# A macaron transformer block in fp16 pairs: gates in three parts, x ahead of W2, new queue orders and PSUM banks

### What is the reference?

```python
x = x + 0.5 * ffn(layernorm(x))
x = x + attn(layernorm(x))
x = x + 0.5 * ffn(layernorm(x))
# ffn: two "mole" layers (128 -> 512 -> 128) with relu between
def mole(x, W, b, A, Bm, Rw):            # E = 3 experts, R = 8
    gates = softmax(einsum('bsd,de->bse', x, Rw))
    z = einsum('bsd,edr->ebsr', x, A)
    zg = z * transpose(gates, (2, 0, 1))[..., None]
    return x @ W + b + (1 / R) * einsum('ebsr,erh->bsh', zg, Bm)
# attn: 16 heads, q and k of 16, v of 8; phi(x) = [1, x/2, (x (x) x)/(4*sqrt(2))]
A = tril(phi(q) @ phi(k).T)
y = (A @ v) / (rowsum(A) + 1e-12)
out = y @ Wo
```

### What does the change do?

The gates chain is split into three functions: `gates` (up to the fp32 product), `zs_hi` (the two fp16 high copies) and `zs_lo` (the low one). In four of the nine rounds (round 1 of the first feed-forward; rounds 1, 2 and 4 of the second) ScalarE makes the high copies, from `zg`; in the others VectorE does, as before. The loads of x for items 2 and 3 are issued ahead of W2. The residuals of item 2 in the first feed-forward and of items 1 and 0 in the second go over ScalarE and GpSimd in place of VectorE. Which of ScalarE and VectorE takes a norm, a q copy or a v copy changes for several items. Every queue has a new order, and nearly all PSUM banks are new. The last item of the second feed-forward is now item 2. The diff, cut to its core:

```diff
+    def zs_both(self, r):
+
+        return self.zs_sb[:, r, 0:len(self.rounds[r]), :, :, 0:ER].rearrange("p i t k c -> p (i t) k c")[:, :, 0:3:2, :]
...
             rec = sm.rearrange("p i t -> p (i t)").unsqueeze(2)
-            e.tensor_tensor(zg, ze, rec.broadcast_to([P, n * ST, ER]), ALU.mult)
-            self.chain.after(e.tensor_tensor(zs[:, :, 0:3:2, :], ze.unsqueeze(2).broadcast_to([P, n * ST, 2, ER]),
-                                             rec.unsqueeze(3).broadcast_to([P, n * ST, 2, ER]), ALU.mult))
-            self.chain.wait(e)
+            e.tensor_tensor(zg, ze, rec.broadcast_to([P, n * ST, ER]), ALU.mult).then_inc(self.gated, 1)
+
+        def zs_hi(r):
+            n = len(self.rounds[r])
+            ze = self.ze[:, r, 0:n, :, :].rearrange("p i t c -> p (i t) c")
+            rec = self.sm[:, r, 0:n, :].rearrange("p i t -> p (i t)").unsqueeze(2).unsqueeze(3)
+            e.tensor_tensor(self.zs_both(r), ze.unsqueeze(2).broadcast_to([P, n * ST, 2, ER]),
+                            rec.broadcast_to([P, n * ST, 2, ER]), ALU.mult).then_inc(self.zs_hi, 1)
+
+        def zs_lo(r):
+            n = len(self.rounds[r])
+            zs = self.zs_sb[:, r, 0:n, :, :, 0:ER].rearrange("p i t k c -> p (i t) k c")
+            zg = self.zg[:, r, 0:n, :, :].rearrange("p i t c -> p (i t) c")
             e.tensor_tensor(zs[:, :, 1, :], zg, zs[:, :, 0, :], ALU.subtract).then_inc(self.zs, 1)
...
+        def zs_hi(r):
+            n = len(self.rounds[r])
+            zg = self.zg[:, r, 0:n, :, :].rearrange("p i t c -> p (i t) c")
+            e.activation(self.zs_both(r), zg.unsqueeze(2).broadcast_to([P, n * ST, 2, ER]), ACT.Copy).then_inc(self.zs_hi_act, 1)
+
...
         ff1 = FeedForward(nc, ctx, "ff1", m, [[(1, 0), (1, 1)], [(2, 0), (1, 2)], [(2, 1), (1, 3)], [(2, 3), (2, 2)]], {
-            "xT": [0, 1, 0, 0], "hidden": [[2, 4], [3, 1], [6, 1], [3, 0]],
-            "y": [5, 4, 5, 6], "gates": {0: 0}, "zsT1": [0, 5, 2, 7], "zsT2": [3, 2, 1, 2]})
+            "xT": [0, 1, 5, 2], "hidden": [[3, 4], [0, 1], [3, 1], [0, 2]],
+            "y": [6, 4, 5, 7], "gates": {0: 2}, "zsT1": [2, 6, 5, 5], "zsT2": [2, 7, 0, 1]})
...
             f1.mean_var(1)
+            dve.tensor_reduce(m.parity[:, :], m.ident32[:, :].rearrange("p (a e c) -> p e a c", a=4, e=2), AX.XY, ALU.add).then_inc(parity, 1)
             dve.wait_ge(first_there, 16)
             dve.tensor_scalar(m.arh[:, :], first_in[:, 0:ZW], WS * WS, None, ALU.mult).then_inc(ar_hi, 1)
             dve.wait_ge(ar_hi, 1)
             low_part(m.arl[:, :], m.arh[:, :], first_in[:, 0:ZW], WS * WS, ar_made)
-            dve.tensor_reduce(m.parity[:, :], m.ident32[:, :].rearrange("p (a e c) -> p e a c", a=4, e=2), AX.XY, ALU.add).then_inc(parity, 1)
             dve.wait_ge(w1_hi, 1)
             low_part(m.w1l[:, 0:256], m.w1h[:, 0:256], first_in[:, FW + 0:FW + 256], WS, w1_made)
             dve.wait_ge(ff1.rstd, 2)
             f1.norm(1)
             dve.wait_ge(ff1.xT_hi, 1)
             f1.xT_lo(0)
-            dve.wait_ge(b1_hi, 1)
-            low_part(m.b1s[LOW, :], m.b1s[LOW, :], stack1_in[LOW, :], row_scale[LOW, 0:1], b1_made)
+            dve.wait_ge(w1_made, 1)
+            low_part(m.w1l[:, 256:512], m.w1h[:, 256:512], first_in[:, FW + 256:FW + 512], WS, w1_made)
+            dve.wait_ge(x_in[2], 16)
+            f1.stats(2)
             dve.wait_ge(ff1.xT_hi, 2)
             f1.xT_lo(1)
-            low_part(m.w1l[:, 256:512], m.w1h[:, 256:512], first_in[:, FW + 256:FW + 512], WS, w1_made)
-            dve.wait_ge(ff1.z1_ps, 2)
-            f1.logits(0)
-            dve.wait_ge(x_in[2], 16)
-            f1.stats(2)
-            dve.wait_ge(ff1.exps, 1)
-            f1.gates(0)
             dve.wait_ge(ff1.stats, 3)
             f1.mean_var(2)
             dve.wait_ge(x_in[3], 16)
             f1.stats(3)
+            dve.wait_ge(ff1.z1_ps, 2)
+            f1.logits(0)
+            dve.wait_ge(ff1.stats, 4)
+            f1.mean_var(3)
+            dve.wait_ge(ff1.rstd, 3)
+            f1.shift(2)
+            dve.wait_ge(ff1.exps, 1)
+            f1.gates(0)
+            f1.zs_hi(0)
+            dve.wait_ge(ff1.zs_hi, 1)
+            f1.zs_lo(0)
+            low_part(m.b1s[LOW, :], m.b1s[LOW, :], stack1_in[LOW, :], row_scale[LOW, 0:1], b1_made)
+            dve.wait_ge(ff1.rstd, 4)
+            f1.norm(3)
             dve.wait_ge(w2_hi, 1)
             low_part(m.w2l[:, :, :], m.w2h[:, :, :], second_in[:, :, 0:YW], WS, w2_made)
-            dve.wait_ge(ff1.rstd, 3)
-            f1.norm(2)
-            dve.wait_ge(ff1.stats, 4)
-            f1.mean_var(3)
+            dve.wait_ge(ff1.xT_hi, 3)
+            f1.xT_lo(2)
             dve.wait_ge(ff1.h_hi, 1)
             f1.h_lo(0, 0)
             dve.wait_ge(ff1.h_hi, 2)
             f1.h_lo(0, 1)
-            dve.wait_ge(ff1.rstd, 4)
-            f1.shift(3)
             dve.wait_ge(ff1.h_hi, 3)
-            f1.h_lo(1, 1)
-            dve.wait_ge(ff1.xT_hi, 3)
-            f1.xT_lo(2)
-            dve.wait_ge(ff1.h_hi, 4)
             f1.h_lo(1, 0)
-            dve.wait_ge(ff1.z1_ps, 3)
-            f1.logits(1)
             dve.wait_ge(ff1.xT_hi, 4)
             f1.xT_lo(3)
+            dve.wait_ge(ff1.z2_ps, 1)
+            f1.logits(1)
+            f1.h_lo(1, 1)
             dve.wait_ge(ff1.exps, 2)
             f1.gates(1)
             dve.wait_ge(ff1.z2_ps, 2)
             f1.logits(2)
-            dve.wait_ge(b2_hi, 1)
+            dve.wait_ge(ff1.zs_hi_act, 1)
+            f1.zs_lo(1)
             low_part(m.b2s[LOW, :], m.b2s[LOW, :], stack2_in[LOW, :], row_scale[LOW, 1:2], b2_made)
             dve.wait_ge(ff1.exps, 3)
             f1.gates(2)
+            f1.zs_hi(2)
+            dve.wait_ge(ff1.zs_hi, 2)
+            f1.zs_lo(2)
...
             f1.mean_var(1)
+            dve.tensor_reduce(m.parity[:, :], m.ident32[:, :].rearrange("p (a e c) -> p e a c", a=4, e=2), AX.XY, ALU.add).then_inc(parity, 1)
             dve.wait_ge(first_there, 16)
             dve.tensor_scalar(m.arh[:, :], first_in[:, 0:ZW], WS * WS, None, ALU.mult).then_inc(ar_hi, 1)
             dve.wait_ge(ar_hi, 1)
             low_part(m.arl[:, :], m.arh[:, :], first_in[:, 0:ZW], WS * WS, ar_made)
-            dve.tensor_reduce(m.parity[:, :], m.ident32[:, :].rearrange("p (a e c) -> p e a c", a=4, e=2), AX.XY, ALU.add).then_inc(parity, 1)
             dve.wait_ge(w1_hi, 1)
             low_part(m.w1l[:, 0:256], m.w1h[:, 0:256], first_in[:, FW + 0:FW + 256], WS, w1_made)
             dve.wait_ge(ff1.rstd, 2)
             f1.norm(1)
             dve.wait_ge(ff1.xT_hi, 1)
             f1.xT_lo(0)
-            dve.wait_ge(b1_hi, 1)
-            low_part(m.b1s[LOW, :], m.b1s[LOW, :], stack1_in[LOW, :], row_scale[LOW, 0:1], b1_made)
+            dve.wait_ge(w1_made, 1)
+            low_part(m.w1l[:, 256:512], m.w1h[:, 256:512], first_in[:, FW + 256:FW + 512], WS, w1_made)
+            dve.wait_ge(x_in[2], 16)
+            f1.stats(2)
             dve.wait_ge(ff1.xT_hi, 2)
             f1.xT_lo(1)
-            low_part(m.w1l[:, 256:512], m.w1h[:, 256:512], first_in[:, FW + 256:FW + 512], WS, w1_made)
-            dve.wait_ge(ff1.z1_ps, 2)
-            f1.logits(0)
-            dve.wait_ge(x_in[2], 16)
-            f1.stats(2)
-            dve.wait_ge(ff1.exps, 1)
-            f1.gates(0)
             dve.wait_ge(ff1.stats, 3)
             f1.mean_var(2)
             dve.wait_ge(x_in[3], 16)
             f1.stats(3)
+            dve.wait_ge(ff1.z1_ps, 2)
+            f1.logits(0)
+            dve.wait_ge(ff1.stats, 4)
+            f1.mean_var(3)
+            dve.wait_ge(ff1.rstd, 3)
+            f1.shift(2)
+            dve.wait_ge(ff1.exps, 1)
+            f1.gates(0)
+            f1.zs_hi(0)
+            dve.wait_ge(ff1.zs_hi, 1)
+            f1.zs_lo(0)
+            low_part(m.b1s[LOW, :], m.b1s[LOW, :], stack1_in[LOW, :], row_scale[LOW, 0:1], b1_made)
+            dve.wait_ge(ff1.rstd, 4)
+            f1.norm(3)
             dve.wait_ge(w2_hi, 1)
             low_part(m.w2l[:, :, :], m.w2h[:, :, :], second_in[:, :, 0:YW], WS, w2_made)
-            dve.wait_ge(ff1.rstd, 3)
-            f1.norm(2)
-            dve.wait_ge(ff1.stats, 4)
-            f1.mean_var(3)
+            dve.wait_ge(ff1.xT_hi, 3)
+            f1.xT_lo(2)
             dve.wait_ge(ff1.h_hi, 1)
             f1.h_lo(0, 0)
             dve.wait_ge(ff1.h_hi, 2)
             f1.h_lo(0, 1)
-            dve.wait_ge(ff1.rstd, 4)
-            f1.shift(3)
             dve.wait_ge(ff1.h_hi, 3)
-            f1.h_lo(1, 1)
-            dve.wait_ge(ff1.xT_hi, 3)
-            f1.xT_lo(2)
-            dve.wait_ge(ff1.h_hi, 4)
             f1.h_lo(1, 0)
-            dve.wait_ge(ff1.z1_ps, 3)
-            f1.logits(1)
             dve.wait_ge(ff1.xT_hi, 4)
             f1.xT_lo(3)
+            dve.wait_ge(ff1.z2_ps, 1)
+            f1.logits(1)
+            f1.h_lo(1, 1)
             dve.wait_ge(ff1.exps, 2)
             f1.gates(1)
...
             a.q_rest(0, 1)
```

(263 more changed lines are left out.)

569 lines of the change are left out of this document (261 added, 308 removed).

### Where does the old version spend its time?

How to read it: one execution, slowest core, us unless ns; L and a number is a source line. 1 busy time by engine, 2 the same in 40 slices (tenths; PEclk the granted TensorE clock), 3 DMA queues, 4 the chain that set the end, 5 groups by cost and what they waited for, 6 DMA issues and landing times.

```text
span 87.4 us, 2647 instructions; the slowest of 8 cores (87.0 to 87.4 us)
## 1 busy us (share of the span) xinstructions
PE 76.9 (88%) x1051; PEld 56.3 (64%) x1051; DVE 70.0 (80%) x257; ACT 61.4 (70%) x120; POOL 36.5 (42%) x99
## 2 busy tenths in 40 slices
PE   4957899998999696879999999999999999999720
PEld 1325668976978552555588556666769799989510
DVE  4568999999998999968934878177689999879960
ACT  6857349765955999999999999979733664347200
POOL 4642035003423006989799884679911102000000
PEclk9999999999999999999999999999999999999997
DMA  1889200000000000000000000000000000020031
GB/s 32 126 245 294 112 4 7 0 0 0 0 0 11 0 0 0 4 7 0 0 0 7 0 0 7 0 7 4 0 0 7 0 0 0 0 67 0 0 120 60
DMA packets 1964, 2.46 MB, mean 28 GB/s; under 512 B 224, under 2 KB 1600, under 8 KB 1952
## 3 DMA queue, kind: packets, MB, share of 16 engines
q1 hardware_dynamic: 1952, 2.29, 9.6%
HBM read 1.77 MB, written 0.52 MB: 26 GB/s over the span
## 4 chain that ended last, share of the span: by engine, by line
PE 54%; DVE 25%; ACT 8%; DMA 5%; SPq 2%; issue 2%
PE ps L533 32%; PE ps L299 18%; DVE hl L249 5%; DMA stack_in<-inputs 5%; ACT G L499 4%; DVE ff_zs_sb L242 2%; ACT G_last L499 2%; PE ps L303 2%; DVE ff_zs_sb L239 2%; DVE ff_zg L238 2%; PE ps L322 2%; DVE ff_ze L230 1%; PE ps L608 1%; DVE ff_lg L218 1%; DVE awl L873 1%
## 5 line engine op out<-in xcount | busy, mean ns | idle before, releaser
L499 ACT ACTIVATE G<-ps 128x1024 f32<-128x1024 f32 x16 | 16.0, 1038 | 0.3 <-PE ps L533 0.2
L522 POOL TENSOR_SCALAR_AFFINE_SELECT G<-G 128x256 f32<-128x256 f32 x32 | 11.9, 406 | 3.1 <-ACT G L499 1.5
L522 POOL TENSOR_SCALAR_AFFINE_SELECT G_last<-G_last 128x256 f32<-128x256 f32 x32 | 11.8, 407 | 1.0 <-ACT G_last L499 0.9
L119 POOL TENSOR_TENSOR ff_rs<-ff_ve,neg_half 128x2 f32<-128x2 f32 x8 | 5.5, 692 | 15.0 <-DVE ff_ve L92 14.9
L275 ACT ACTIVATE hh<-ps 128x512 f16<-128x512 f32 x16 | 9.0, 595 | 3.5 <-PE ps L299 3.5
L249 DVE SCALAR_TENSOR_TENSOR hl<-ps,hh 128x512 f16<-128x512 f32 x16 | 10.5, 680 | 0.0
L299 PE MATMUL ps<-w2h,hh 128*128 128x155 f16 x64 | 10.3, 231 | 0.0
L299 PE MATMUL ps<-w2l,hh 128*128 128x155 f16 x64 | 10.3, 231 | 0.0
L533 PE MATMUL ps<-G,vf 128*32 128x256 f32 x128 | 10.0, 384 | 0.0
L499 ACT ACTIVATE G_last<-ps 128x1024 f32<-128x1024 f32 x8 | 8.1, 1046 | 0.6 <-PE ps L533 0.6
L299 PE MATMUL ps<-xh,w1h 128*128 128x256 f16 x32 | 7.7, 273 | 0.1
(11 more groups left out here) (135 smaller groups left out, 218.4 us busy)
## 6 DMA issues: line engine op xcount, KB each, us to landing
x_sb<-inputs SPq DMA_DIRECT2D x4, 128.0 KB, 3.6
out_x<-x_sb SPq DMA_DIRECT2D x4, 128.0 KB, 2.0
aw_in<-inputs SPq DMA_DIRECT2D x1, 384.0 KB, 5.8
second_in<-inputs SPq DMA_DIRECT2D x1, 320.0 KB, 5.1
stack_in<-inputs SPq DMA_DIRECT2D x1, 192.0 KB, 4.7
first_in<-inputs SPq DMA_DIRECT2D x1, 144.0 KB, 4.2
first_in<-inputs SPq DMA_DIRECT2D x1, 128.0 KB, 4.6
stack_in<-inputs SPq DMA_DIRECT2D x1, 48.0 KB, 5.4
```

The lines of the kernel that those rows point to most:

```text
L119: e.tensor_tensor(self.rs[:, s, :], self.ve[:, s, :], self.m.neg_half[:, :], ALU.pow).then_inc(self.rstd, 1)
L499: e.activation(self.squared(b, part, pair), self.score_pair(b, part, pair), ACT.Square, bias=1.0, scale=0.25 / (WS * WS)).then_inc(self.sq ...
L522: last = e.affine_select(out=g[:, k:k + 2, :], in_=g[:, k:k + 2, :], compare_op=ALU.is_ge, fill=0.0, base=0, pattern=[[0, 2], [1, P]], cha ...
```

### How fast was the old version?

| | before |
|---|---|
| median of 3 runs | 89.41 us (89.4 to 89.5) |
| profiled execution, its own time | 89.15 us |
| span of the slowest core (5) | 87.4 us (all cores 87.0 to 87.4) |
| TensorE (PE) busy | 76.9 us, 88% |
| VectorE (DVE) busy | 70.0 us, 80% |
| ScalarE (ACT) busy | 61.4 us, 70% |
| GpSimd (POOL) busy | 36.5 us, 42% |

### Did it help?

Slower: a run takes 1.3% more time than it did.

| | before | after |
|---|---|---|
| median | 89.41 us (89.03 to 89.5, 5 runs) | 90.43 us (90.33 to 90.64, 5 runs) |
| ratio to before | | 1.0133 (95% interval 1.0109 to 1.0158) |
| profiled execution, its own time | 89.15 us | 90.43 us |
| span of the slowest core | 87.4 us | 88.7 us |
| TensorE, VectorE, ScalarE, GpSimd busy | 76.9, 70.0, 61.4, 36.5 us | 78.6, 68.7, 64.1, 39.7 us |

A forecast was written before the change was run, and what follows sets the result against it. Bounds: VectorE from about 10 us to the first squares, ScalarE to 40 us, then TensorE until the last stage. Gains of 1.1 + 0.3 less 0.5 gave 0.9 us net, so 88.5 us, range 87.2 to 89.9.

The forecast's parts named there:

- Start: On VectorE up to the first squares: wait 0.3, one fp16 high copy 0.35 and one residual 0.42 us saved, nearly 1.1 us.
- the wait for the stack: VectorE's wait for the bias and adapter stack before the first gates: 0.27 us, counted as about 0.3 us gained.
- Projections ahead of the first scores: Item 1's projections before the first scores, where TensorE was said to wait 0.75 us for a square: 0.3 us gained.
- ScalarE's added copies: A y copy and one q copy put on ScalarE ahead of the squares: some 0.5 us lost.
- Later stages: Stages said to be TensorE's: a copy taken from VectorE brings nothing there.
- Tail: Last gates in series on VectorE to a residual at 84.61 us; one residual leaves, a handover is added: 0.
- The way named for the slow side: ScalarE's added copies move later squares and masks by 1.1 us, start's gain lost in waits: about 90.2 us; slower 0.28.

### Why was the prediction wrong?

**The main cause was not in it: TensorE's clock.** The new order gave TensorE two waits of 0.96 and 1.06 us between 32 and 35 us, and behind them the granted clock fell to half for about 3.4 us on some cores, which cost such a core 1.4 us. In five executions 11 of 40 cores fell, at least one each time (the four of the profiled one all behind these waits), and the slowest core sets the time: its median went from 87.7 to 88.7 us, while the slowest core without a fallen clock went only from 87.65 to 87.9 us. Within one execution of the changed kernel, from VectorE's first low part of a hidden layer to its last residual, the four cores with a fallen clock took 72.06 to 72.10 us and the four others 70.57 to 70.65; the kernel before took 70.78 to 70.83. With idle-filling products in the two waits alone the ratio to before fell from 1.0133 to 1.0062 and 6 of 72 cores still fell, the profiled one of them in the start, at 9 to 12 us. With such products at the start too, no core of 56 fell, and the kernel took 89.67 us beside 89.31 us of before, in place of 90.43 beside 89.41. So half to two thirds of the loss of 1.33% is the clock. The start's share in it is uncertain, since the kernel before has as much idle time there (TensorE works 2.63 of the 4 us from 5 to 9 us on core 0), and with only four products moved near 33 us it lost the clock of one core of eight there too. The prediction looked at TensorE's idle time only as time to be won or lost, and put what a hole does to the products behind it at nothing. The Trainium skill, "TensorE: Matmul & The Clock Gate", Part 1, says that a monitor of how busy the engine has been gates its clock to one of two rates, 1.2 or 2.4 GHz, and that it runs freely and does not restart with the kernel. The trace agrees on the two rates (1.00 and 0.50); that the same hole took the clock of cores 1, 2, 5 and 7 and not of 0, 3, 4 and 6 fits a monitor that stands elsewhere on each core, but no run here shows its state.

**Start: a gain of 1.1 us was forecast on VectorE (the wait for the stack, one high copy, one residual).** Right in direction, less than half in size. On core 0, where the clock stayed, the first square starts at 31.59 us, before at 32.04: 0.45 us. The gain lies wholly behind the first low part of a hidden layer (17.88 us from there to the first square in place of 18.43). Ahead of it, where the 0.3 us of the wait for the stack had been counted, the new order gained nothing: that low part starts at 13.71 us, before at 13.61.

**Projections ahead of the first scores: 0.3 us less waiting of TensorE.** This step failed outright. The wait of 0.75 us that it was read from is a weight load's at 35.27 us, behind the second group of scores, and not the gap that the moved products stood in. The products moved forward had been filling the gap between the first score groups; the first square takes its 1.0 us all the same, so the gap became an empty one. TensorE's wait there was 0.59 us before and 0.96 after on core 0, and behind it came the second wait of 1.06.

**ScalarE's added copies: 0.5 us lost.** They did not delay the first square: the scores that it squares end at 31.54 us on core 0 (31.15 + 0.39), and it starts at 31.59. So this cost did not appear at that place. What was lost came from TensorE's waits instead: TensorE is idle 1.67 us between 30 and 40 us before and 2.06 us after on core 0. Over 5 to 80 us it is idle 3.00 + 1.67 + 0.00 = 4.67 us before and 2.65 + 2.06 + 0.10 = 4.81 us after. TensorE sets the pace from 40 us on, so the 0.45 us won ahead of the squares were handed back, by 2.06 + 0.10 - 1.67 = 0.49 us more of idle time: the last low part of a hidden layer starts at 80.28 us after and 80.20 before.

**Later stages: "a copy taken from VectorE brings nothing there".** Wrong. The change also moved four high copies of the gates from VectorE to ScalarE. With those copies put back on VectorE (and TensorE's two waits filled in both kernels) it took 90.86 in place of 90.15 us. Two rounds of gates run back to back on VectorE at 75 to 77 us, and TensorE's transpose waits for a low copy at their end; the two high copies of 0.35 us stood in that chain. The split of the gates is worth 0.5 to 0.7 us in this order: 0.5 us in the stretch where the transpose waits, 0.7 us in the whole time. What it replaced in the order of before was not measured.

**Tail: no difference.** Nearly so: from the start of the last low part to the start of the last residual it is 4.24 us before and 4.08 after on core 0.

**The way named for the slow side gave 90.2 us, close to the measured 90.43, but by another mechanism.** It had every square 1.1 us later, "with a hole or two more of TensorE behind it". The holes came, but the squares were not later: the first was 0.45 us earlier. With the two waits filled, and the ScalarE work left as it was, the ratio to before fell from 1.0133 to 1.0062. That the number was close is luck.

What stays open is the 0.45 points that are left when no clock falls. They lie ahead of the first low part of a hidden layer: from there to the last residual the kernel with all idle-filling products takes 70.61 to 70.67 us, 0.2 less than before, so neither the order behind that point nor the added products cost anything there. But it reaches that point at 13.98 to 14.53 us on its eight cores, the kernel before at 13.60 to 13.83. Part of it is in this stretch itself: from the first low part of x^T to that point the changed kernel takes 6.52 to 6.53 us and before took 6.19 to 6.42. Another part is when x^T is there: its first low part starts at 7.41 to 7.52 us on the eight cores before, at 7.13 to 7.53 after, and at 7.50 to 8.08 in a kernel with the start of after and only the v projection moved at 34 us. It differs from execution to execution, and the slowest of eight cores counts. How much of it is the earlier loads of x, the order of VectorE's queue or the products added at the start was not told apart.

### What carries over to other kernels?

When an order of instructions is changed on several cores, look first at the granted clock and span of each core, and at TensorE's waits one by one, with what lies between them, rather than at its idle time over a whole stage: where the clock fell behind two waits of 1 us close together, it cost the core 1.4 us. Products that fill the wait for another engine are not to be moved ahead of it unless something takes their place. An engine's average load doesn't tell whether its work is off the path; a copy of 0.35 us mattered in a stage where TensorE was full, because one transpose waited for the end of its chain.

### What was not expected of the hardware?

- Eight cores with the same instructions and the same two waits (2.0 us idle between 30 and 40 us on each) split: the clock fell on four in one execution and on one in another. The idle time does not sort them: two cores that worked 0.99 of 3 us at 32 to 35 us kept the clock, one that worked 1.31 lost it. The price is then that of a maximum over eight: it fell on 11 of 40 cores, and all five executions paid.
- The sum of idle time from 30 to 40 us did not decide: 2.14 us idle with the clock kept (a wait of 1.18 us and smaller ones, in the kernel before with four products moved), 2.03 us with the clock lost (0.96 and 1.06 us near each other, in the changed kernel).
- A fallen stretch lasted about 3.4 us on each of the seven cores where a profile shows one, four at 35 to 39 us and three at 8 to 12 us, though TensorE was busy almost throughout it.
